# Block transforms of a long convolution split evenly a second time, with the block sums made before kv is stored

### What is the reference?

```python
xn = layernorm(x)
q, k = dwconv3(xn @ Wq.T + bq), dwconv3(xn @ Wk.T + bk)   # along the tokens
v = xn @ Wv.T + bv
kv = k * v
y = irfft(rfft(kv, 2*L) * rfft(ssm_kernel, 2*L))[:L]      # causal convolution, per channel
y = (y + kv * D_skip) * q
h = clip(round((xn @ W1.T) / 0.1)) * 0.1
out = x + (y @ Wo.T + bo) + gelu(h) @ W2.T
```

### Which lines change?

The sum of two neighbouring blocks is split again: its two halves of 256 tokens are added (for the even frequencies' even half) and subtracted (for their odd half). An f unit then has, in its even part, two terms per output half where there were four; its odd part and the k units keep four, the k units with the first table read twice over. VectorE makes sums, their second sums and differences, and the differences of blocks at the end of each channel tile's projections, from one kv buffer, in the layout of channels by tokens. The tile stored in DRAM grows from 3072 to 5120 columns, and a group loads five transposed tiles of 1024 columns where it loaded six of 512; there are five buffers for these and five for `X`. `sumdiff` goes. Semaphores, buffer places and the inverse table's order follow; cut to its core:

```diff
@@ -278,13 +287,12 @@
         E.dma_start(out=k.q_sp[128 * c:128 * c + 128, :], in_=k.qcv[c % 2][:, :]).then_inc(k.q_st[c % 2], 16)
 
     def kvt_load(n):
-        i, j = n // 6, n % 6
-        for h in range(2):
-            E.wait_ge(k.kv_st[h], 16 * (i + 1))
-        if n >= 8:
-            E.wait_ge(k.sd_ok, 5 * ((n - 8) // 6) + min((n - 8) % 6, 4) + 1)
-        E.dma_start(out=k.kvt[n % 8].rearrange("p (k c) -> p k c", k=4),
-                    in_=k.kv_sp[GC * i:GC * i + GC, P * j:P * j + P], transpose=True).then_inc(k.t_in[n % 8], 16)
+        i, c = n // 5, n % 5
+        E.wait_ge(k.kv_st, 32 * (i + 1))
+        if n >= 5:
+            E.wait_ge(k.fb_mm, fb_count(n - 5))
+        E.dma_start(out=k.kvt[c].rearrange("p (k c) -> p k c", k=8),
+                    in_=k.kv_sp[GC * i:GC * i + GC, 1024 * c:1024 * c + 1024], transpose=True).then_inc(k.t_in[c], 16)
 
     def q_load(n):
         E.dma_start(out=k.qy[n % 4][:, :], in_=k.q_sp[128 * n:128 * n + 128, :]).then_inc(k.q_in[n % 4], 16)
@@ -294,10 +302,10 @@
         E.dma_start(out=k.y2_sp[128 * n:128 * n + 128, :], in_=k.qy[n % 4][:, :]).then_inc(k.y_st[n % 4], 16)
 
     for c in range(EC):
-        E.wait_ge(k.v_ev, 6 * (c + 1))
-        E.dma_start(out=k.kv_sp[128 * c:128 * c + 128, :], in_=k.kv[c % 2][:, :]).then_inc(k.kv_st[c % 2], 16)
+        E.wait_ge(k.p_ok, c + 1)
+        E.dma_start(out=k.kv_sp[128 * c:128 * c + 128, :], in_=k.kp[:, :]).then_inc(k.kv_st, 16)
         if c == 3:
-            for n in range(5):
+            for n in range(2):
                 kvt_load(n)
         if c == 4:
             E.wait_ge(k.q_st[0], 128)
...
@@ -509,11 +517,16 @@
             E.wait_ge(k.ssm_in[n % 4], 16 * (n // 4 + 1))
             if x == 0:
                 E.wait_ge(k.d_ok, i + 1)
-            src = [k.ssm[n % 4], k.ssm[n % 4]]
+            src = k.ssm[n % 4]
+            ee = [(c, 256 * (c % 2)) for c in range(4)]
+            eo = [(c, 512 + 256 * c) for c in range(4)]
+            od = [(c, 1536 + 512 * c) for c in range(4)]
         else:
-            n = 5 * i + x
-            E.wait_ge(k.sd_ok, n + 1)
-            src = k.sd[n % 2]
+            E.wait_ge(k.t_in[x], 16 * (i + 1))
+            src = k.kvt[x]
+            ee = [(c, 256 * c) for c in range(2)]
+            eo = [(2 + c, 512 + 256 * c) for c in range(2)]
+            od = [(4 + c, 1536 + 512 * c) for c in range(4)]
         for jj in range(4):
             F = 36 * i + 4 * UPOS[(kind, x)] + jj
             im, ty = jj // 2, jj % 2
@@ -522,10 +535,14 @@
             else:
                 E.wait_ge(k.fb_ev, F - 3)
             for hf in range(2):
-                for c in range(4):
-                    t0 = 2048 * ty + 512 * c + 256 * im + 128 * hf
+                if ty == 0:
+                    terms = [(c, t0 + 128 * im) for c, t0 in (ee, eo)[hf]]
+                else:
+                    terms = [(c, t0 + 256 * im + 128 * hf) for c, t0 in od]
+                for c, t0 in terms:
                     mm = E.matmul(bank[F % 4][:, 256 * hf:256 * hf + 256], k.tabf[:, t0:t0 + 128],
-                                  src[ty][:, 256 * c:256 * c + 256], start=(c == 0), stop=(c == 3))
+                                  src[:, 256 * c:256 * c + 256], start=(c == terms[0][0]),
+                                  stop=(c == terms[-1][0]))
             mm.then_inc(k.fb_mm, 1)
 
     def inverse(i, hf):
@@ -662,6 +679,8 @@
     E.wait_ge(k.qc_ok, 16)
     for c in range(EC):
         kp = k.kpre[c % 2]
+        if c >= 1:
+            E.wait_ge(k.p_ok, c)
         w0, w1, w2 = (con[:, C_CK + 16 * j + c:C_CK + 16 * j + c + 1] for j in range(3))
         for b in range(NB):
             E.wait_ge(k.k_ev, 7 * c + KV_NEED[b])
@@ -679,16 +698,30 @@
             E.scalar_tensor_tensor(k.cv[:, o:o + 512], kp[:, o:o + 512], w0, k.cv[:, o:o + 512],
                                    OP.mult, OP.add).then_inc(k.c_ok, 1)
             ch += 2
-        if c >= 2:
-            E.wait_ge(k.kv_st[c % 2], 16 * (c // 2))
+        if c == 0:
+            E.wait_ge(k.q_st[0], 128)
+            E.wait_ge(k.q_st[1], 128)
+        else:
+            E.wait_ge(k.pc_ok, 2 * c)
         for b in range(NB):
             J = 13 * c + 7 + b
             o = 512 * b
             E.wait_ge(k.v_mm, 6 * c + b + 1)
             E.wait_ge(k.c_ok, 6 * c + b + 1)
-            E.scalar_tensor_tensor(k.kv[c % 2][:, o:o + 512], bank[J % 8],
+            E.scalar_tensor_tensor(k.kv[:, o:o + 512], bank[J % 8],
                                    con[:, BVM + 16 * b + c:BVM + 16 * b + c + 1], k.cv[:, o:o + 512],
                                    OP.add, OP.mult).then_inc(k.v_ev, 1)
+        E.wait_ge(k.v_ev, 6 * (c + 1))
+        E.tensor_add(k.ks[:, :], k.kv[:, 0:2560], k.kv[:, 512:3072]).then_inc(k.pc_ok, 1)
+        if c >= 1:
+            E.wait_ge(k.kv_st, 16 * c)
+        pair = k.kp.rearrange("p (c n) -> p c n", c=5)
+        ks = k.ks.rearrange("p (c n) -> p c n", c=5)
+        E.tensor_sub(pair[:, :, 512:1024], k.kv[:, 0:2560].rearrange("p (c n) -> p c n", c=5),
+                     k.kv[:, 512:3072].rearrange("p (c n) -> p c n", c=5)).then_inc(k.pc_ok, 1)
+        E.wait_ge(k.pc_ok, 2 * c + 1)
+        E.tensor_add(pair[:, :, 0:256], ks[:, :, 0:256], ks[:, :, 256:512])
+        E.tensor_sub(pair[:, :, 256:512], ks[:, :, 0:256], ks[:, :, 256:512]).then_inc(k.p_ok, 1)
 
     def rounding(j):
         z = k.fw[j % 2]
@@ -701,16 +734,6 @@
         E.wait_ge(k.f_ch, j + 1)
         E.tensor_scalar(z[:, :], z[:, :], ROUND, 0.1, OP.subtract, OP.mult).then_inc(k.g_ok, 1)
 
-    def sumdiff(n):
-        i, c = n // 5, n % 5
-        a, b = 6 * i + c, 6 * i + c + 1
-        E.wait_ge(k.t_in[a % 8], 16 * (a // 8 + 1))
-        E.wait_ge(k.t_in[b % 8], 16 * (b // 8 + 1))
-        if n >= 2:
-            E.wait_ge(k.fb_mm, fb_count(n - 2))
-        E.tensor_add(k.sd[n % 2][0][:, :], k.kvt[a % 8][:, :], k.kvt[b % 8][:, :])
-        E.tensor_sub(k.sd[n % 2][1][:, :], k.kvt[a % 8][:, :], k.kvt[b % 8][:, :]).then_inc(k.sd_ok, 1)
-
     def dfold(i):
         n = 4 * i + 3
         s = k.ssm[n % 4]
@@ -722,7 +745,7 @@
         E.wait_ge(k.fb_ev, 36 * i + STEP_NEED[m])
         kh = k.KH[(3 - m) % 2]
         ks = (kh[:, 0:2048], kh[:, 1024:3072])
-        xs = (k.X[(5 * i + 3 - m) % 4], k.X[(5 * i + 4 - m) % 4])
+        xs = (k.X[3 - m], k.X[4 - m])
         if m == 3:
             if i >= 1:
                 E.wait_ge(k.z_ok, 2 * i)
...
@@ -769,29 +792,20 @@
     for j in range(6):
         rounding(j)
     E.wait_ge(k.v_mm, 96)
-    for i in range(2):
-        E.wait_ge(k.kv_st[i], 128)
-    sumdiff(0)
-    sumdiff(1)
     for i in range(NG):
-        sumdiff(5 * i + 2)
         step(i, 3)
         rounding(6 + 2 * i)
         dfold(i)
-        sumdiff(5 * i + 3)
+        if i == 0:
+            E.wait_ge(k.kv_st, 256)
         step(i, 2)
         if i >= 1:
             gate(i - 1, 0)
-        sumdiff(5 * i + 4)
         step(i, 1)
         rounding(7 + 2 * i)
         if i >= 1:
             gate(i - 1, 1)
-        if i + 1 < NG:
-            sumdiff(5 * i + 5)
         step(i, 0)
-        if i + 1 < NG:
-            sumdiff(5 * i + 6)
         combine(i)
     for j in range(22, 28):
         rounding(j)
...
@@ -896,7 +910,7 @@
             if n >= 2:
                 E.wait_ge(k.st_ok, n - 1)
         else:
-            n = 5 * i + x - 4
+            n = 5 * i + x - 5
             if n >= 0:
                 E.wait_ge(k.st_ok, 4 * (n // 5) + X_LAST[n % 5])
         for jj in range(4):
@@ -909,9 +923,9 @@
                     E.copy(kh[:, 2048 + o:2560 + o], bank[F % 4])
                 E.copy(kh[:, o:o + 512], bank[F % 4]).then_inc(k.fb_ev, 1)
             else:
-                E.copy(k.X[(5 * i + x) % 4][:, o:o + 512], bank[F % 4]).then_inc(k.fb_ev, 1)
-
-    E.wait_ge(k.v_ev, 96)
+                E.copy(k.X[x][:, o:o + 512], bank[F % 4]).then_inc(k.fb_ev, 1)
+
+    E.wait_ge(k.p_ok, 16)
     E.wait_ge(k.q_st[0], 128)
     E.wait_ge(k.q_st[1], 128)
     for j in range(6):
...
```

More of the change, by code:

```diff
@@ L29 @@
 NCON = 192
+TF = 512 + 1024 + 2048
 BVM = 192
@@ L34, in make_tables, with rows @@
     n = np.arange(P, dtype=np.float64)[:, None]
+    h = np.arange(128, dtype=np.float64)[None, :]
     j = np.arange(256, dtype=np.float64)[None, :]
-    ev = 2.0 * np.pi * n * (2 * j) / 1024.0
+    ee = 2.0 * np.pi * n * (4 * h) / 1024.0
+    eo = 2.0 * np.pi * n * (4 * h + 2) / 1024.0
     od = 2.0 * np.pi * n * (2 * j + 1) / 1024.0
[L38 to L42, removed]
+    ee_im = -np.sin(ee)
+    ee_im[:, 0] = np.cos(np.pi * n[:, 0])
+    def rows(t):
+        m = t.shape[0] // 128
+        return t.reshape(m, 128, -1).transpose(1, 0, 2).reshape(128, -1)
+    tf = np.concatenate([rows(np.concatenate([np.cos(ee), ee_im], 1)[:256]),
+                         rows(np.concatenate([np.cos(eo), -np.sin(eo)], 1)),
+                         rows(np.concatenate([np.cos(od), -np.sin(od)], 1))], 1)
     t = 512.0 + np.arange(512, dtype=np.float64)[None, :]
```

(31 more changed lines are left out.)

### Where does the old version spend its time?

The page is one execution under the profiler, slowest core; times in us unless marked ns, Lnnn a source line. Parts: engine busy times, 40 slices in busy tenths (PEclk is TensorE's granted clock), DMA queues, the critical chain, the costliest instruction groups (busy, mean ns, idle before and its releaser), DMA issues.

```text
span 2199.5 us, 30261 instructions; the slowest of 8 cores (2191.5 to 2199.5 us)
## 1 busy us (share of the span) xinstructions
PE 2117.3 (96%) x11664; PEld 1125.7 (51%) x11664; DVE 1010.6 (46%) x1560; ACT 448.5 (20%) x759; POOL 120.6 (5%) x227
## 2 busy tenths in 40 slices
PE   2799999999999999999999999999999999999999
PEld 1576445445445444676777744444444444444444
DVE  4796433433433433799999964444430010100101
ACT  3554101101101101554555511111110000000000
POOL 0000000000000000000000000000000000000000
PEclk9799999999999999999999999999999999999999
DMA  7685234322212213534444146444456474674641
GB/s 197 193 229 131 51 65 80 69 48 58 44 34 58 44 34 71 93 79 86 87 82 87 44 87 111 80 76 76 77 97 142 83 148 77 122 113 80 148 80 62
DMA packets 106909, 199.23 MB, mean 91 GB/s; under 512 B 57104, under 2 KB 57232, under 8 KB 102800
## 3 DMA queue, kind: packets, MB, share of 16 engines
q0 software_dynamic: 31216, 111.20, 30.6%
q1 hardware_dynamic: 70944, 77.71, 12.3%
q10 hardware_dynamic: 4608, 8.39, 1.1%
HBM read 266.51 MB, written 29.36 MB: 135 GB/s over the span
## 4 chain that ended last, share of the span: by engine, by line
PE 81%; DVE 9%; issue 6%; DMA 3%; ACT 0%; DVEq 0%; SPq 0%; ACTq 0%
PE ps L585 20%; PE ps L502 18%; PE ps L467 15%; PE ps L477 15%; PE ps L444 5%; PE ps L593 4%; PE ps L527 3%; DMA xt<-x_slab 2%; DVE S L740 1%; DVE pt L746 1%; DVE S L730 1%; DVE pt L736 1%; DVE sd L712 1%; DMA xr<-x_slab 1%; DMA out<-xr 1%
## 5 line engine op out<-in xcount | busy, mean ns | idle before, releaser
L585 PE MATMUL ps<-w,a 128*128 128x512 bf16 x2048 | 443.0, 379 | 2.4 <-DVE xr L818 2.4
L502 PE MATMUL ps<-xn_own,w 128*128 128x512 bf16 x2048 | 445.3, 378 | 0.0
L585 PEld LDWEIGHTS ps<-w,a 128*128 128x128 bf16 x2048 | 200.2, 98 | 244.5 <-issue 3.3
L502 PEld LDWEIGHTS ps<-xn_own,w 128*128 128x128 bf16 x2048 | 198.1, 97 | 240.3
L467 PE MATMUL ps<-xn_halo,w 128*128 128x410 bf16 (+1 forms) x1280 | 224.5, 336 | 1.8 <-ACT xn_halo L867 1.8
L477 PE MATMUL ps<-xn_halo,w 128*128 128x512 bf16 x1024 | 223.7, 378 | 0.0
L818 DVE TENSOR_TENSOR xr<-ps,xr 128x512 f32<-128x512 f32 x32 | 22.1, 691 | 434.5 <-PE ps L593 434.5
L467 PEld LDWEIGHTS ps<-xn_halo,w 128*128 128x128 bf16 x1280 | 123.9, 97 | 101.1 <-issue 2.0
L689 DVE SCALAR_TENSOR_TENSOR kv<-ps,cons,kconv 128x512 bf16<-128x512 f32 x96 | 72.1, 751 | 223.7 <-PE ps L477 223.6
L698 DVE TENSOR_SCALAR fw<-ps 128x512 f32<-128x512 f32 x128 | 88.3, 690 | 182.2 <-PE ps L502 182.2
L527 PE MATMUL ps<-sd,tab_f 128*128 128x256 bf16 x1280 | 151.3, 278 | 17.2 <-DVE sd L712 13.2
(11 more groups left out here) (69 smaller groups left out, 1567.2 us busy)
## 6 DMA issues: line engine op xcount, KB each, us to landing
w<-w POOLq DMA_DIRECT2D x128, 512.0 KB, 5.1
xt<-x_slab SPq DMA_DIRECT2D x25, 1024.0 KB, 6.9
kv_sp<-kv SPq DMA_DIRECT2D x16, 768.0 KB, 7.8
w<-wq POOLq DMA_DIRECT2D x16, 512.0 KB, 7.6
w<-wk POOLq DMA_DIRECT2D x16, 512.0 KB, 5.1
w<-wv POOLq DMA_DIRECT2D x16, 512.0 KB, 7.3
ssm<-ssm POOLq DMA_DIRECT2D x32, 256.0 KB, 3.8
xr<-x_slab SPq DMA_DIRECT2D x32, 256.0 KB, 5.2
```

The source lines that it names most:

```text
L502: mm = E.matmul(bank[ffn_bank(j)], w[i % 4][:, 128 * h:128 * h + 128], xo[:, o:o + 512], start=(h == 0), stop=(h == 15))
L585: mm = E.matmul(bank[(tc + 2) % 8], k.a[:, 1024 * c + 128 * tc:1024 * c + 128 * tc + 128], w[i % 4][:, 512 * kk:512 * kk + 512], start=(c ...
```

### How long did it take before?

| | before |
|---|---|
| time, median of 3 (us) | 2200.49 (2197.66 to 2593.14) |
| profiled execution, its time (us) | 2201.01 |
| profiled execution, span of the slowest core (us) | 2199.5 |
| spans of the 8 cores (us) | 2191.5 to 2199.5 |
| mean granted clock of TensorE | 0.990 to 0.995 of full speed |
| TensorE busy | 2117.3 us, 96% of the span |
| VectorE busy | 1010.6 us, 46% |
| ScalarE busy | 448.5 us, 20% |

### What was expected?

In the block-transform groups TensorE and VectorE were both taken as nearly full, TensorE a shade longer after the change. Gains of 36 us (matmuls) and 7 us (waits), about 42 us, gave 2159 us, range 2147 to 2174.

### What happened to the run time?

Run time went down by 2.3%.

| | before | after |
|---|---|---|
| time, median (us) | 2200.49 (2197.66 to 2200.96) | 2150.24 (2147.91 to 2152.25) |
| ratio, 95% interval | | 0.9773 (0.976 to 0.9785) |
| profiled execution, span of the slowest core (us) | 2199.5 | 2150.7 |
| first to last block-transform matmul, most cores (us) | 378.7 | 328.7 to 329.2 |
| projections of k and v (us) | 664.0 to 664.1 | 664.0 to 664.1 |

The kernel is 50 us faster, 2.3%, and its time lies inside the range of the forecast. By the starts of the matmuls on each of the eight cores, nearly all of it lies in one place: the stretch of the units is 49.7 us shorter on the typical core. The layer norm with q takes 198 to 205 us, by core, in both kernels, and what follows the units 925.4 to 928.1 us before and 925.3 to 925.4 after.

A forecast was written before the change was run, and what follows sets the result against it.

The forecast's parts named there:

- the pace of a group: In the eight groups of block transforms: a group falls from 48.3 us to about 41.5 by VectorE, about 42 by TensorE.
- the sums cost nothing in the projections: In the projections: new sums cost VectorE 7 to 9 us per channel tile, against 8.20 us of waiting; TensorE unaffected.
- the sum of the gain: In the eight groups of block transforms: 36 us from matmuls plus 7 from waits, about 42 us gained.
- The matmuls' term: On TensorE, even half of 40 signal units: 16 matmuls fall to 8, saving 0.9 us per unit, 36 us in all.
- The waits' term: In the groups, TensorE's 13.2 us of waits for sums go; with new eviction waits, half is kept as gain, 7 us.
- The way to a slower kernel: In the groups: a doubled transposing load grows far more than twofold, five outlast a group; at 53 us, about 2240 us.

### Why was the prediction right?

**The main cause.** Before, VectorE's work held each of the eight groups of block transforms at 47 to 48 us, with TensorE's own 45.25 us close under it; the change took the sums off VectorE and matmuls off TensorE together, and a group fell to 41.5 us. The kernel won 50 us (2200.5 to 2150.2). With the sums moved alone it won 21 us (ratio 0.9905), with the matmuls cut alone 3 us (0.9985): 24 together, less than half of what both give at once. With both, and ten additions per group that nothing reads put on VectorE, 38 of the 50 us were lost again and a group was back at 47.08 us, so it is the amount of VectorE's work that counts.

A unit is the transform of one block; the stretch below runs from the first to the last unit.

| kernel | a group, us | first to last unit matmul, us | TensorE's waits there, us |
|---|---|---|---|
| before | 48.03 | 378.7 | 17.2 |
| matmuls cut alone | 48.29 | 375.7 to 377.2 | 39.9 |
| both, and VectorE's work put back | 47.08 | 368.2 to 374.1 | 35.4 |
| sums moved alone | 45.25 | 358.0 to 360.0 | 2.5 |
| after (both) | 41.50 | 328.7 to 329.2 (one core 338.5) | 5.7 |

(Waits are of one core: core 0, except with the sums moved alone, where it is core 5, the slowest.)

**Right: the pace of a group.** The forecast took 6.8 us of sums from a group's 48.3 and came to 41.5 by VectorE and about 42 by TensorE. Measured is 41.50, from 48.03, so 6.5 us less; that the tenth agrees is luck. It had TensorE a shade the longer; it is VectorE, which no longer waits for spectra at a group's start, while TensorE on core 0 waits 0.34 us in each of three later groups for a buffer of the spectra `KH` that VectorE has to read first. TensorE's own work, 45.25 us less 40 matmuls of 0.109 us, is an estimated 40.9.

**Right: the sums cost nothing in the projections.** Forecast were 7 to 9 us per channel tile, in a gap of 8.2 us. They take about 7 us, the gap shrank to 1.06 us, and the projections of k and v last 664.0 to 664.1 us in both kernels.

**Mis-sized: the sum of the gain, 36 us for matmuls and 7 us for waits.** The forecast's own pace, about 42 us a group from 48.3, is (48.3 - 42) x 8 = 50 us in eight groups, which is what was measured. But its total was added up from what each engine saves: 36 + 7, which is 43 and was carried on as 42, and so the time 2159 us, 9 us too slow. Both terms missed, in opposite directions (by 7 too much and 14 too little, as shown below), and that they partly cancelled is luck. The larger chance, 0.55, was given to a gain within 2%; the gain was 2.3%.

The matmuls' term is about right as TensorE's work: a unit of 32 starts 3.49 us ahead of the next, so their starts stand 0.109 us apart, and 320 are 34.9 us. As time it was too large: with the sums already moved, cutting them shortened the stretch from 358.0 to 329.0, 29.0 us. About 3 us went into new waits (2.5 to 5.7) and 1.3 into slower matmuls behind a wait of the first group.

The waits' term is the one that failed. Of the 13.2 us of waits for sums, half was to be kept as gain; but moving the sums alone shortened the stretch by 20.7 us on half of the cores (378.7 to 358.0) and by about 19 on the others. Of these 20.7, 14.7 are waits (17.2 to 2.5). The other 6.0 are the same matmuls run faster: 378.7 - 17.2 = 361.5 us before, 355.5 after, with the granted clock of the stretch up from 0.99 to 1.00. The forecast had no term for that. (In the other order, the matmuls first, the shares would be 3 and 47 us: neither change has a worth of its own.)

**Not settled by its sum: which engine was to be relieved.** The forecast gave the larger share to the matmuls, as though each were worth its time by itself. The run with the matmuls cut alone shows that it was not so while VectorE was as it was: the waits rose by 22.7 us, and the clock of the stretch fell to 0.96. By the Trainium skill ("Perfetto Trace Analysis", section "Identifying the Most-Contended Engine") the engine with the highest occupancy is optimized first, with a warning that matmul busy time is not a good measure of how close TensorE is to its limit. Here occupancy would name TensorE, by a hair: before, it was busy 361.6 and VectorE 358.4 us of 378.8. Relieving it alone gave 3 us, relieving VectorE alone 21, and so two shares this close don't tell which engine to relieve first.

**The way to a slower kernel** was that the transposing loads, doubled in size, would outlast a group. Their median from issue to landing went from 3.5 to 6.1 us on the slowest cores of the two kernels (from 4.1 to 5.1 on core 0), less than double, and five of them fit into a group of 41.5. Only in the first group, and on one core alone by more than 0.5 us, did a unit wait for its load:

```profile
907.82 4.76 PE L543 MATMUL ps<-kvt,tab_f 128*128 128x256 bf16 x24 [7.80 <-DMA kvt<-kv_sp]
```

This load is issued right behind the last and now larger store of kv, on the same queue, which may be why it came late. That was not tried. With the additions put back on VectorE such waits struck another core (core 1, 5.5 us), with the sums moved alone none; why only one core at a time shows them by more than 0.5 us stays open.

### What carries over to other kernels?

Where two engines are both over 94% busy in a stage, price a change by the pace of one round of the stage, the larger of the two engines' work per round, and not by adding what each engine saves: here 3 us and 21 us alone were 50 us together. The larger of the two is only a lower bound: with the matmuls cut alone a group took 48.3 us, where VectorE's own work is 47.1. Look for the idle time that another stage gives away: the new sums took twice the time of the old, 117 us for 54, and cost nothing, because VectorE waited 8 us per channel tile there for TensorE. A run that puts spare work on the engine suspected, with nothing waiting for it, tells throughput from latency.

### What did the runs show of the hardware?

A short wait can cost TensorE more than its own length. In the kernel before, a unit that began after 2.20 us of waiting took 5.32 us where an undisturbed one takes 3.66; in the windows the granted clock is 1.00 during the wait, 0.67 over that unit, so part of it ran at the lower of the two levels (1.2 and 2.4 GHz). The next unit took 3.66 us again, and the clock is 1.00 in the one behind it:

```profile
992.11 5.32 PE L527 MATMUL ps<-sd,tab_f 128*128 128x256 bf16 x32 [2.20 <-DVE sd L712]
997.27 3.66 PE L527 MATMUL ps<-ssm,tab_f 128*128 128x256 bf16 x32
1000.76 3.66 PE L527 MATMUL ps<-sd,tab_f 128*128 128x256 bf16 x32
...
1041.15 3.65 PE L527 MATMUL ps<-sd,tab_f 128*128 128x256 bf16 x32 [1.96 <-DVE sd L712]
```
```profile
992.11:997.27 5.16, 5.16 (x33) 3.92 (x34) 4.07 (x10) 1.76 (x3) 0.00 (x0) 0.67 0.27 54
989.90:992.10 2.20, 0.01 (x1) 0.02 (x1) 2.20 (x4) 0.00 (x0) 0.00 (x0) 1.00 0.33 73
1001.00:1004.00 3.00, 3.00 (x30) 2.70 (x28) 2.89 (x4) 2.14 (x5) 0.53 (x1) 1.00 0.45 66
```

It doesn't follow each wait: the unit at 1041.15 us, behind 1.96 us of waiting, took 3.65 us. What sets the two apart was not tried.

Two-input operations of VectorE cost by their types: 2560 columns took 2.83 us from bf16 to float32 and 1.49 us from bf16 to bf16, in blocks of 512 columns, and 1280 columns from float32 to bf16 1.49 us. The Trainium skill ("VectorE: DVE Perf Modes", section "The TRN2 errata") gives (N + 151) / 0.96 ns for an addition of float32, by which an estimate is 2824 ns for 2560 columns and 1491 for 1280; the additions of the kernel after took 2826 and 1485 or 1486 on average, and so within 0.4% the formula holds here also where only one side, the output or the inputs, is float32.
